# Later slots for the two norms of the next batch's preparation, and for the residual's store

### Which function is being tuned?

```python
# layer 1: an adapter whose weights are made from the condition
down = relu(einsum('bld,bnd->bln', x, Wd_b) + bd)
x = x + einsum('bln,bdn->bld', down, Wu_b) + bu
# layer 2: layer norm (the first norm of the preparation)
out = (x - mean) * rsqrt(var + 1e-5) * weight + bias
x = (out + tanh(cond @ lin_w.T + lin_b)) * weight + bias
# layer 3: attention with 16 heads of 32, then a gated FFN
a = gamma * x * rsqrt(mean(x * x) + 1e-6) + beta      # the second norm of the preparation
x = x + a_alpha * attention(a)
f = f_gamma * x * rsqrt(mean(x * x) + 1e-6) + f_beta
x = x + f_alpha * (silu(f @ gate_w.T) * (f @ hidden_w.T) @ out_w.T + out_b)
```

### What was edited?

Parts 6 to 9 of the preparation move from slots 27, 30, 41 and 44 to 65, 67, 75 and 78, with the square, the sum and the split that go with them. This holds for steps 1 to 6; step 0 keeps its own lists, and step 7 prepares nothing. The store of the next batch's residual goes from behind the fifteenth of the step's weight loads to behind the last.

```diff
-PREP_AT = [4, 7, 9, 11, 13, 18, 27, 30, 41, 44]
-SUM_AT = [14, 23, 37]
-SQUARE_AT = [21, 35]
-HIGH_AT = 50
+PREP_AT = [4, 7, 9, 11, 13, 18, 65, 67, 75, 78]
+SUM_AT = [14, 23, 72]
+SQUARE_AT = [21, 70]
+HIGH_AT = 82
...
                         load(b, i, units[i])
                         if i == 6:
                             load_residual(b)
-                        if i == 14 and not last:
-                            store_residual(b + 1)
                     if not last:
+                        store_residual(b + 1)
                         for c in range(C):
                             store_out(b - 1, c)
```

### What did one profiled run look like?

The page is one execution under the profiler, slowest core; times in us unless marked ns, Lnnn a source line. Parts: engine busy times, 40 slices in busy tenths (PEclk is TensorE's granted clock), DMA queues, the critical chain, the costliest instruction groups (busy, mean ns, idle before and its releaser), DMA issues. The chain is left out here.

```text
span 2898.8 us, 44073 instructions
## 1 busy us (share of the span) xinstructions
PE 2719.7 (94%) x17908; PEld 1337.2 (46%) x17938; DVE 1761.3 (61%) x2448; ACT 1339.0 (46%) x1813; POOL 828.1 (29%) x453
## 2 busy tenths in 40 slices
PE   8899999999998778999989999999999998999999
PEld 4344454454444334445445444444444544544544
DVE  5778778778766474663664556466367366466432
ACT  4233333334322275365266267347437526637521
POOL 0400000000001163354156056146335415605511
PEclk9999999999999877999999999999999999999999
DMA  5544344354673602423522621622442352261232
GB/s 205 174 150 168 135 157 153 126 173 160 218 245 100 167 15 70 128 73 97 156 69 74 182 81 60 174 79 75 121 134 73 96 155 71 74 167 66 67 116 88
DMA packets 181578, 354.23 MB, mean 122 GB/s; under 512 B 46592, under 2 KB 104064, under 8 KB 175104
## 3 DMA queue, kind: packets, MB, share of 16 engines
q1 hardware_dynamic: 181376, 351.41, 38.2%
HBM read 280.05 MB, written 54.53 MB: 115 GB/s over the span
## 5 line engine op out<-in xcount | busy, mean ns | idle before, releaser
L1600 PE MATMUL ps_f<-f_hi,wring 128*128 128x512 f16 x2048 | 661.2, 379 | 9.2 <-DVE f_lo L2084 9.2
L1494 POOL TENSOR_TENSOR split_p<-prob,split_p 128x1024 f16<-128x1024 f32 x256 | 544.9, 2132 | 359.6 <-ACT split_p L1790 359.3
L2000 DVE TENSOR_REDUCE q_max<-ps_s 128x1 f32<-128x512 f32 x490 | 333.4, 685 | 132.5 <-PE ps_s L1608 131.5
L536 PE MATMUL ps_u<-h_hi,up_hi 128*128 128x512 f16 x1024 | 390.1, 381 | 14.9 <-DVE h_lo L757 14.8
L1781 ACT ACTIVATE prob<-ps_t 128x512 f32<-128x512 f32 x491 | 288.1, 592 | 227.0 <-PE ps_t L1624 200.3
L537 PE MATMUL ps_u<-h_lo,up_hi 128*128 128x512 f16 x1024 | 390.3, 381 | 0.0
L538 PE MATMUL ps_u<-h_hi,up_lo 128*128 128x512 f16 x1024 | 390.2, 381 | 0.0
L1600 PE MATMUL ps_f<-f_lo,wring 128*128 128x512 f16 x1024 | 388.3, 379 | 0.0
L1479 POOL TENSOR_TENSOR g_lo<-g,g_hi 128x512 f16<-128x512 f32 x128 | 165.7, 1294 | 705.2 <-ACT g_hi L1818 705.2
L1600 PEld LDWEIGHTS ps_f<-f_hi,wring 128*128 128x128 f16 x2048 | 199.1, 97 | 253.3 <-DVE f_lo L2084 13.5
L1600 PE MATMUL ps_f<-g_hi,wring 128*128 128x512 f16 x1024 | 313.3, 378 | 0.0
(11 more groups left out here) (280 smaller groups left out, 4433.7 us busy)
## 6 DMA issues: line engine op xcount, KB each, us to landing
ring<-in_hyper SPq DMA_DIRECT2D x128, 512.0 KB, 4.1
wring<-split_gh SPq DMA_DIRECT2D x128, 512.0 KB, 3.3
wring<-split_attn SPq DMA_DIRECT2D x64, 512.0 KB, 4.3
wring<-split_out SPq DMA_DIRECT2D x64, 512.0 KB, 3.8
qs<-split_p SPq DMA_DIRECT2D x96, 128.0 KB, 4.5
ks<-split_p SPq DMA_DIRECT2D x96, 128.0 KB, 4.6
x_next<-in_x SPq DMA_DIRECT2D x8, 1024.0 KB, 7.1
ring<-in_up SPq DMA_DIRECT2D x16, 512.0 KB, 4.1
```

Source lines behind the costliest of these rows:

```text
L536: nc.tensor.matmul(bank, hi, h0_hi[:, c, :], start=(c == 0), stop=False)
L1494: nc.gpsimd.tensor_tensor(p_lo[:, h % 2, two, :], prob[:, two, :], p_hi[:, h % 2, two, :], ALU.subtract).then_inc(p_lo_done, 1)
L1600: mm = nc.tensor.matmul(ps_f[:, bank, :], lo if term == 2 else hi, r_lo if term == 1 else r_hi, start=(q == 0), stop=(q == count - 1))
L2000: nc.vector.tensor_reduce(q_max[:, gp % 2, qb, r:r + 1], ps, AX.X, ALU.max)\
```

### How long did it take before?

| | before |
|---|---|
| median of 3 runs | 2904.49 us (2902.14 to 2905.61) |
| the profiled execution: time, span | 2900.71 us, 2898.8 us |
| granted TensorE clock, mean | 0.978 |
| PE (TensorE) busy | 2719.7 us, 94% |
| DVE (VectorE) busy | 1761.3 us, 61% |
| ACT (ScalarE) busy | 1339.0 us, 46% |
| POOL (GpSimd) busy | 828.1 us, 29% |

### Did it help?

Slower: a run takes 1.0% more time than it did.

| | before | after |
|---|---|---|
| median of 4 runs | 2903.31 us (2899.56 to 2905.61) | 2932.52 us (2931.15 to 2934.07) |
| ratio, 95% interval | | 1.0103 (1.0089 to 1.0117) |
| span of the profiled execution | 2898.8 us | 2932.3 us |
| granted TensorE clock, mean | 0.978 | 0.967 |
| PE busy | 2719.7 us | 2745.4 us |

The kernel is 29 us slower, about 5 us for each of the six steps that the change touches.

A forecast was written before the change was run, and what follows sets the result against it. TensorE was taken to bound the kernel, slowed mid-step by score banks held for preparation results. Some 35 us won less 18 us lost late in six steps gave 17 us off: 2887 us, range 2870 to 2906.

The forecast's parts named there:

- What holds TensorE up before, and what leaves the path: Middle of a step: waits of 14.5, 10.4 and 3.9 us, plus 6 us for neg_max, go; some 35 us won.
- two-bank score ring: Mid-step score banks: a preparation result holds one until ScalarE or VectorE frees it; slots 27 to 44 lose these holds.
- VectorE has room: 12.2 of 40 us busy: After slot 64: VectorE, busy 12.2 of 40 us, can take the moved work; no cost given.
- ScalarE has not; exponentials run late: After slot 64: ScalarE gets nearly 10 us against 9.2 idle, TensorE waits; 2 to 4 us a step with shorter gaps.
- The shorter gaps: Late slots: less distance root to broadcast and square to sum to root; within 18 us shared with ScalarE's load.
- The strongest way to the other side: ScalarE's 10 us a step all land on TensorE, 60 us against 35, about 2929 us; slower by over 0.2%: 0.13.
- The residual's later store: Store behind the last weight load: meets no transfer that anything waits for soon; no cost in the sum.

### Why was the prediction wrong?

The kernel was forecast at 2887 us and measured at 2932.5 us, 1.03% slower than before (0.89 to 1.17%), outside the range of 2870 to 2906.

**The main cause.** The four f32 operations of VectorE that condition the first norm (multiply by a weight, add a value) meet GpSimd's splits of the probabilities in their new slot and are held up by them: 6.94 us for 1.92 us in each of six steps. They stand in VectorE's queue ahead of the operation for the FFN's gate, so the FFN matmuls stop for 5.4 us, six times, 32.4 us in all, and TensorE then runs at the lower clock for a while. With only the four operations changed, to a form that reads SBUF once and PSUM once and so adds another value, they took 2.72 us beside a GpSimd that worked without a break, and the kernel took 2902.4 us. With the second norm alone moved it took 2885.3 us. So about 30 of the 47 us between the change and its better half are this (28 of 45 by the ratios to the kernel before). With GpSimd's splits halved and VectorE's code untouched the four took 3.47 us, and the stop was 1.9 us. The Trainium skill, page "SBUF — State Buffer", section "Who interferes with whom", has VectorE and GpSimd share a pair of ports that one instruction holds to its end, and counts `tensor_scalar`, when it runs in a mode with two ports, among those that need it. The runs agree, with 6.94 us beside GpSimd's splits, 1.92 us where GpSimd was just done, and 2.72 us in the form with the operand in PSUM; they show the hold, and not the port or the mode.

**What holds TensorE up before, and what leaves the path.** The forecast counted 35 us of TensorE's waits as won, by taking the norms' results out of the two-bank score ring in the middle of the step. This was right and rather too low: 39.8 us of them are gone, since the wait for the negated row maxima (`neg_max`) gave back 11 us and not 6. All but the 14.5 us for the second norm's scaling belonged to the first norm: with the second norm alone moved, the wait for the root (10.4 us), that for the first norm's scaling (3.9 us) and that for `neg_max` (17.9 us) were as before.

**"VectorE has room: 12.2 of 40 us busy."** This is the step that failed: from VectorE's idle share behind slot 64 the forecast took it that the norms' work there costs nothing, and gave it no term in the sum. The number was true, but room in a sum of busy time does not say how long one operation takes there. The four operations took 6.94 us and not 1.92, beside a GpSimd that the same row already had busy for 28.4 of 40 us, and the stops behind them cost 32.4 us of waiting. Nor did the forecast ask what stands behind a long block in the queue: an FFN tile lies in one of only two banks until VectorE has read it.

**"ScalarE has not; exponentials run late."** The forecast expected TensorE to wait for ScalarE, which is 30.8 of 40 us busy there and gets nearly 10 us more a step. The pressure was put on the wrong engine. The waits of the transposed scores for the exponentials stayed at 4.5 us, and in the stop of TensorE ScalarE was busy for 1.95 of 6.00 us. With one of the two late roots, its table loads and the split in place, ScalarE was busy for 9.70 of 10 us around the root, and TensorE did not stop. With all of the late load in place and GpSimd's splits halved in the whole kernel, which helps elsewhere too, it took 2880.5 us in the one execution there is. What the load may do is shift the time at which GpSimd gets its work: GpSimd stood idle for 5.5 us until ScalarE was through with the first root and its table loads, and then had four operations in a row.

**The shorter gaps.** The forecast named the shorter distances from square to sum to root, and priced them together with ScalarE at 18 us. TensorE's wait for GpSimd's sum, from which the root is taken, grew by 9.7 us, to 11.4 us, and to 17.6 us when the conditioning was fast. With the fast conditioning and the second root two slots later this wait fell to 1.5 us, and one of 12.5 us came for `g_lo`, GpSimd's low half of the FFN's product, for 6 us of gain in all (2896.3 us): GpSimd ran 9 us without a gap there.

**The clock was left out of the sum.** The forecast had no term for it. TensorE spent 51.0 us at the lower level after and 3.4 us before, and half of the 47.6 us between them, 23.8 us, is time lost. About two thirds of the 51 us stand behind the stops for the gate and a third behind the waits for the sum. So the account of TensorE is 32.4 + 9.7 for the two waits that grew, 23.8 for the clock, some 9 us in smaller rows (the turned outputs 3.7, split probabilities 2.7, row maxima 2.8), less 39.8 us: 35 us, against 33.5 us between the two spans; rows that fell by some 4 us in all are left out of it.

**The strongest way to the other side.** This rival let all 10 us a step of ScalarE's load land on TensorE, and named 2929 us, close to the time measured. The number was met by chance, as the mechanism is another: with the second norm moved alone, and so one of the two roots and the split on ScalarE late, the kernel was 16 us faster.

**The residual's later store.** Rightly taken as free: moved alone it gave a ratio of 1.0001 (0.9991 to 1.0010).

What stays open: the 17 us between the fast conditioning with both norms late (2902.4 us) and the second norm alone (2885.3 us). The rows put them on GpSimd's queue and the clock behind its waits, and moving the root moved that wait to `g_lo`; no run took the sum off GpSimd. Nor did a run test why GpSimd's operations stand in a row beside the conditioning; that ScalarE hands them over late, behind the first root's table loads, is only read from the timeline.

### What carries over to other kernels?

Before an operation is moved, look at what the other engines that it may share something with are doing in its new place, and not only at its own engine's idle share: four operations of 0.54 us became 6.94 us beside a busy GpSimd. The price of a block in an engine's queue is set by what stands behind it: ahead of the FFN's gate it was a stop of 5.4 us, and with the block two slots later and 3.72 us long, ahead of the FFN's product, one of 3.7 us. So long blocks of side work do not belong in front of what TensorE needs next. Stops of TensorE like these are paid twice, here with 32.4 us of waiting and about 17 us of the lower clock behind it. When a change moves several parts, time the parts alone: here one half was worth 16 us, and the other, on top of it, cost 47.

### What did the runs show of the hardware that was not expected?

The times fit a hold turn by turn: between two GpSimd operations in a row one VectorE operation got in, and the next VectorE operation waited for the next GpSimd operation, 1.12, 1.38, 2.34, 2.34 us for four operations beside four of GpSimd. GpSimd paid as well, but little: 1.35 us for its 1.15 us, and 4.56 us for a pair that took 4.25. A VectorE operation of 128x2048 with one input in SBUF and one in PSUM took its 2.29 us beside a GpSimd operation (in step 1) and without one (before step 1, at 1011.6 us), and the conditioning with its second operand in PSUM kept 0.74 us each. VectorE's subtraction for `on_lo`, with two inputs in SBUF, ranges from 0.69 to 1.72 us over the changed kernel for the same shape, which would fit the same hold; no run isolated it.

The clock fell behind short waits too, though not each time. In the changed kernel TensorE waited 1.5 to 1.7 us for the sum once in each of the six steps, and five times it then ran at the lower level for some 3.4 us. With the fast conditioning this wait was 2.7 us; in step 1 the granted clock behind it stayed at 1.00, and in step 2 it was 0.53 in the next 2 us.
